# A fused attention, MLP and FP4 feed-forward layer: x tiles normalised later in the queue, weight transposes spread, cast loads moved

**Trace summary.** How to read it: one execution, slowest core, us unless ns; L and a number is a source line. 1 busy time by engine, 2 the same in 40 slices (tenths; PEclk the granted TensorE clock), 3 DMA queues, 4 the chain that set the end, 5 groups by cost and what they waited for, 6 DMA issues and landing times.

```text
span 2156.2 us, 27688 instructions; the slowest of 8 cores (2131.5 to 2156.2 us)
## 1 busy us (share of the span) xinstructions
PE 1906.5 (88%) x9126; PEld 883.9 (41%) x9126; DVE 1654.8 (77%) x2015; ACT 784.4 (36%) x993; POOL 387.2 (18%) x356
## 2 busy tenths in 40 slices
PE   5888897873989889899879799999999999999997
PEld 2433343331434444444334344444444444444443
DVE  3687887763698897888831788889888898988886
ACT  4557774542533424544511122222222222222221
POOL 1262344425423422422400000000000000000000
PEclk9999998986999999999989999999999999999999
DMA  8669776654465474465457833333333332323332
GB/s 285 189 182 247 223 233 184 201 140 143 116 163 160 115 181 127 127 185 150 102 120 148 173 95 82 81 92 91 91 78 88 99 86 72 98 74 82 86 81 66
DMA packets 369374, 287.59 MB, mean 133 GB/s; under 512 B 301136, under 2 KB 310352, under 8 KB 368208
## 3 DMA queue, kind: packets, MB, share of 16 engines
q1 hardware_dynamic: 369232, 285.82, 50.0%
HBM read 153.63 MB, written 59.24 MB: 99 GB/s over the span
## 4 chain that ended last, share of the span: by engine, by line
PE 37%; DVE 19%; issue 18%; DMA 11%; SPq 7%; ACT 4%; POOL 3%; DVEq 0%; ACTq 0%; POOLq 0%
PE PS L953 15%; PE PS L998 9%; PE PS L779 4%; PE PS L736 3%; PE PS L796 3%; DVE q_am L216 3%; DMA xf<-x 3%; DVE xf L225 3%; DMA xf<-w_gate 3%; DVE ob L250 3%; SPq L850 3%; DMA xf<-w_up 2%; DVE xf L971 2%; DMA stg<-qkvT 2%; DVE atz L711 1%
## 5 line engine op out<-in xcount | busy, mean ns | idle before, releaser
L234 ACT ACTIVATE gam<-xf 128x1024 bf16<-128x1024 f32 (+1 forms) x196 | 197.9, 1010 | 615.5 <-DVE xf L225 609.2
L953 PE MATMUL PS<-wu,xqT 128*128 128x512 bf16 (+1 forms) x1536 | 332.6, 372 | 27.1 <-DVE xf L971 21.6
L953 PE MATMUL PS<-wg,xqT 128*128 128x512 bf16 (+1 forms) x1536 | 319.9, 361 | 3.1 <-DVE so L806 3.1
L216 DVE TENSOR_REDUCE q_am<-xf 128x64 f32<-128x1024 f32 (+1 forms) x196 | 227.8, 1162 | 112.3 <-DMA xf<-w_gate 37.8
L566 PE MATMUL PS<-qkvT_s,xn1T 128*128 128x512 bf16 x1024 | 251.1, 401 | 35.6 <-ACT sq L572 19.0
L244 DVE SCALAR_TENSOR_TENSOR xf<-gam,xf 128x1024 f32<-128x1024 bf16 (+1 forms) x196 | 243.3, 1241 | 51.2 <-ACT gam L234 50.9
L779 PE MATMUL PS<-xn2T,c1T_s 128*128 128x512 bf16 x1024 | 238.9, 389 | 22.4 <-DMA xn2T<-xn 19.5
L225 DVE SCALAR_TENSOR_TENSOR xf<-xf,q_rc 128x1024 f32<-128x1024 f32 (+1 forms) x196 | 245.5, 1252 | 2.7 <-issue 0.2
L250 DVE SCALAR_TENSOR_TENSOR ob<-gam,q_sc 128x1024 bf16<-128x1024 bf16 (+1 forms) x196 | 238.5, 1217 | 10.9 <-DMA hqT<-ob 6.4
L796 PE MATMUL PS<-c2T_s,hdd 128*128 128x512 bf16 x1024 | 225.0, 381 | 18.0 <-DVE so L806 16.6
L998 PE MATMUL PS<-wdA,hqT 128*128 128x512 bf16 x1024 | 229.8, 383 | 11.7 <-DMA hqT<-ob 11.7
(11 more groups left out here) (86 smaller groups left out, 1696.0 us busy)
## 6 DMA issues: line engine op xcount, KB each, us to landing
xa<-x SPq DMA_DIRECT2D x38, 512.0 KB, 5.7
xf<-x SPq DMA_DIRECT2D x32, 512.0 KB, 4.3
xr<-x SPq DMA_DIRECT2D x32, 512.0 KB, 4.7
out<-xr SPq DMA_DIRECT2D x31, 512.0 KB, 3.8
stg<-qkvT SPq DMA_DIRECT2D x24, 512.0 KB, 12.0
xx<-x SPq DMA_DIRECT2D x24, 512.0 KB, 5.1
xf<-w_gate SPq DMA_DIRECT2D x22, 512.0 KB, 6.8
xf<-w_up SPq DMA_DIRECT2D x22, 512.0 KB, 5.5
```

The lines of the kernel that those rows point to most:

```text
L216: S.add("v", lambda v: v.tensor_reduce(am, blk(y), AX, op.max, apply_absolute_value=True), waits=[src_ev, opt("q_nq%d" % (k - 3))], ev="q_ ...
L234: S.add("sc", lambda s: s.activation(gam[k % 2][:, 0:W], xf[k % 3][:, 0:W], AF.Abs, scale=BIG), waits=["q_y%d" % k, opt("q_out%d" % (k - 2 ...
L953: S.add("pe", lambda pe, wts=wts, bi=bi, j=j, b0=b0, ic=ic: pe.matmul(bank(b0 + j, GB[bi][1]), xqT[t % 3][:, ic, :], wts[bi][:, ic, :], st ...
```

**Old kernel.**

| what | us |
|---|---|
| time, median of 3 runs (lowest to highest) | 2168.07 (2162.74 to 2169.94) |
| profiled execution, its own time | 2157.68 |
| span of its slowest core | 2156.2 |
| TensorE matmuls busy | 1906.5 (88%) |
| VectorE busy | 1654.8 (77%) |
| ScalarE busy | 784.4 (36%) |
| GpSimd busy | 387.2 (18%) |

**Computes.**

```python
xn = _layernorm(x)
s = _L0_attn_ref(xn, ...)             # linear attention, projection, GELU MLP
g = _silu(_L0_ffn_ref(xn, w_gate, w_up, w_down))
x = x + s * g

def fp4_quant_dequant(x):             # blocks of 16 along the last dim
    xb = x.reshape(shape[:-1] + (shape[-1] // BLOCK, BLOCK))
    scale = jnp.maximum(jnp.max(jnp.abs(xb), axis=-1, keepdims=True) / 6.0, 1e-12)
    xn = xb / scale
    idx = jnp.searchsorted(_MID, jnp.abs(xn))
    return (_GRID[idx] * jnp.sign(xn) * scale).reshape(shape)

def fp4_linear(x, w):
    return jnp.einsum('bsk,nk->bsn', fp4_quant_dequant(x), fp4_quant_dequant(w))

gate = fp4_linear(x, w_gate); y = fp4_linear(x, w_up)
h = jax.nn.silu(gate) * y
return fp4_linear(h, w_down)
```

**Patch.** The normalising activation of an x tile leaves `load_task` and becomes `xn_task`, queued at step 5 of the period (in the last stage after the period of the third hidden task). The 12 block transposes of w_gate and w_up are queued at other places, one per tile or conv step, four of them earlier; six blocks and several work tiles change their memory. In the first stage the load for a weight cast is queued after the second matmul group of the next tile, where it stood right behind the cast.

```diff
         wg = [at("wg%d" % i, [P, 8, GB[i][1]], BF16, o) for i, o in enumerate(
-            [W2, W2 + 8192, W1, W1 + 8192, QZ + 16384, QZ + 0])]
+            [WK + 24576, W2, W1, W1 + 8192, W2 + 16384, WK + 32768])]
         wu = [at("wu%d" % i, [P, 8, GB[i][1]], BF16, o) for i, o in enumerate(
-            [W2 + 16384, W2 + 24576, WK + 36864, WK + 65600, QZ + 8192, QZ + 4096])]
+            [WK + 49152, W2 + 8192, WK + 36864, WK + 65600, W2 + 24576, WK + 57344])]
...
-        def period(a, b, mid):
+        def period(a, b, mid, late_in):
...
                 if n == 1:
                     mid()
+                if n == 5:
+                    late_in()
...
             tk["ev"] = "q_ld%d" % k
+
+        def xn_task(tk):
+
             if tk["tile"] is not None:
+                k = tk["k"]
+                buf = xf[k % 3][:, 0:tk["W"]]
                 t = tk["tile"]
                 S.add("sc", lambda s: s.activation(buf, buf, AF.Identity,
...
-        def both(cur, prev):
+        def both(cur, prev, ahead=None):
...
+            def late_in():
+                if ahead is not None:
+                    xn_task(ahead)
+
...
-                for c in both(cur, prev):
+                for c in both(cur, prev, tasks[i + 1] if i + 1 < len(tasks) else None):
...
+        nl = 2
...
+                if gi == 1 and t > 4:
+                    while nl < min(nw + 2, len(wjobs)):
+                        load_w(nl)
+                        nl += 1
...
                 cast_w(nw)
-                load_w(nw + 2)
                 nw += 1
...
-                  waits=["xq%d" % t, opt("gu%d" % (t - 3)), "xn2T31", "atT31", "gc2", "x2c31"],
+                  waits=["xq%d" % t, opt("gu%d" % (t - 3)), "xn2T30", "xn2T31", "gc2", "x2c31"],
...
                 pump(PC[1] if nxt else PC[0])
+                if not nxt and oc == 1:
+                    gate_block(0, ["s24", "s25"])
+                if not nxt and oc == 4:
+                    up_block(0, ["s26", "atT30", "atT31"])
+                if not nxt and oc == 7:
+                    gate_block(5, ["xcg31"])
+                if not nxt and oc == 10:
+                    up_block(5, ["xn2T28", "xn2T29"])
             for j in range(4 if nxt else 0):
                 turn_xn2(4 * (s + 1) + j)
-            if s + 2 == NS:
-                gate_block(2, ["pj31"])
-                gate_block(3, ["pj31"])
-                up_block(3, ["pj31"])
             if s + 1 == NS:
-                for i in (0, 1):
-                    gate_block(i, ["c1_7_15"])
-                for i in (0, 1):
-                    up_block(i, ["c1_7_15"])
-                gate_block(4, ["c1_7_15"])
+                gate_block(1, ["c1_7_15"])
+                up_block(1, ["c1_7_15"])
             for j in range(4):
...
+                if s + 2 == NS and j == 0:
+                    gate_block(2, ["pj31"])
+                if s + 2 == NS and j == 1:
+                    gate_block(3, ["pj31"])
+                if s + 2 == NS and j == 2:
+                    up_block(3, ["pj31"])
+                if s + 1 == NS and j == 0:
+                    gate_block(4, ["c1_7_15"])
+                if s + 1 == NS and j == 1:
+                    up_block(4, ["c1_7_15"])
...
-        up_block(4, ["c2_31"])
-        gate_block(5, ["c2_31"])
-        up_block(5, ["c2_31"])
...
             run(h_task(t, 2, gu(t, 2)))
+            if xq is not None:
+                xn_task(xq)
             if t >= 1:
                 down(t - 1)
```

More of the change, by code:

```diff
@@ L181, in build @@
         wg = [at("wg%d" % i, [P, 8, GB[i][1]], BF16, o) for i, o in enumerate(
-            [W2, W2 + 8192, W1, W1 + 8192, QZ + 16384, QZ + 0])]
+            [WK + 24576, W2, W1, W1 + 8192, W2 + 16384, WK + 32768])]
         wu = [at("wu%d" % i, [P, 8, GB[i][1]], BF16, o) for i, o in enumerate(
-            [W2 + 16384, W2 + 24576, WK + 36864, WK + 65600, QZ + 8192, QZ + 4096])]
+            [WK + 49152, W2 + 8192, WK + 36864, WK + 65600, W2 + 24576, WK + 57344])]
         wdA = at("wdA", [P, 16, D], BF16, W3)
         wdB = at("wdB", [P, 6, D], BF16, QZ + 24576)
-        xr = [at("xr%d" % i, [P, D], F32, QZ + 36864 + 4096 * i) for i in range(3)]
+        xr = [at("xr%d" % i, [P, D], F32, QZ + o) for i, o in enumerate([36864, 40960, 12288])]
         hob = ob + [at("ob2", [P, D], BF16, WK + 20480)]
-        sg = [at("sg%d" % i, [P, D], F32, WK + 24576 + 4096 * i) for i in range(2)]
-        sd = at("sd", [P, D], F32, WK + 32768)
+        sg = [at("sg%d" % i, [P, D], F32, QZ + 16384 + 4096 * i) for i in range(2)]
+        sd = at("sd", [P, D], F32, WK + 45056)
         xqT = [at("xqT%d" % i, [P, 8, P], BF16, o) for i, o in enumerate(
-            [WK + 22528, WK + 56320, WK + 58368])]
-        hqT = [at("hqT%d" % i, [P, 22, P], BF16, WK + 45056 + 5632 * i) for i in range(2)]
-        sl = [at("sl%d" % i, [P, D], BF16, WK + 60416 + 2048 * i) for i in range(2)]
+            [WK + 22528, QZ + 45056, QZ + 47104])]
+        hqT = [at("hqT%d" % i, [P, 22, P], BF16, QZ + 5632 * i) for i in range(2)]
+        sl = [at("sl%d" % i, [P, D], BF16, WK + 61440 + 2048 * i) for i in range(2)]
         tasks = []
@@ L327, in mid @@
                     coarse(prev["k"], prev["W"])
-            for c in period(a, b, mid):
+            for c in period(a, b, mid, late_in):
                 yield c
@@ L336, in stream @@
             load_task(tasks[0])
+            xn_task(tasks[0])
             prev = None
@@ L964, in gu @@
                                                AF.Silu),
-                  waits=["g%d_%d" % (t, ci), opt("h%d" % (m - 2)), "x2_31"], ev="sg%d" % m)
+                  waits=["g%d_%d" % (t, ci), opt("h%d" % (m - 2)), "c1_7_15"], ev="sg%d" % m)
             S.ev["pf%d" % n] = S.ev["sg%d" % m]
@@ L1007, in down @@
                     sd[:, lo:hi], PS[:, 512 * b0 + lo:512 * b0 + hi], AF.Silu),
-                    waits=["dn%d" % t, opt("o1_%d" % (t - 1)), opt("o2_%d" % (t - 1)), "x2_31"],
+                    waits=["dn%d" % t, opt("o1_%d" % (t - 1)), opt("o2_%d" % (t - 1)), "sst31", "sst30"],
                     ev="sd%d_%d" % (t, lo))
```

**After the run.** Faster: a run takes 4.4% less time than it did.

The changed kernel took 2073.91 us (median; lowest 2067.6) against 2168.53 us before: 0.9559 of it, 95% interval 0.9529 to 0.9589. In some executions the cores of one die show a lower granted clock and the time is longer (2324.49 us in one of four after the change): the ratios and intervals here leave these executions out, the medians do not.

What follows compares the result with a forecast made beforehand. TensorE was taken to set the pace in the last stage, VectorE close behind; earlier, chains from SyncE's queue hold it up. 18 + 11 + 8 + 10 = 47 us off 2168 gave about 2121 us, range 2090 to 2155.

Steps and rivals of the forecast that it cites:

- the three mechanisms: Work moved in the queues: x-tile activations behind their loads, weight transposes three in a row, cast loads holding SyncE.
- The 18 us: Last stage: with the x-tile activation queued five steps later, 18 of TensorE's 21.6 us waiting for VectorE go.
- finds its data landed: Last stage: the x-tile activation, queued five steps later, would find its load already complete; part of the 18 us.
- The 11 us for the stall in the convolutions: Convolutions: one transpose per tile and the later activation save 11 us of TensorE's 13.75 us stall.
- The 8 us at the start of the last stage: Start of last stage: three transposes less take 8 of TensorE's 11.3 us wait for the transposed hidden tile.
- The two transpose terms: Weight transposes: 11 us at the convolution stall and 8 us at the start of the last stage.
- The 10 us for the cast loads: Loads behind SyncE's 67.4 us of cast waits come earlier; TensorE only partly behind them, so 10 us.
- The way to the slower side: Late cast loads and spread transposes cost 3 us in each of 20 tiles, 60 us, ending near 2181; slower 0.06.

Runs made afterwards that it cites:

- run 40: Not a run number: 40 us is what the run gained with only the nine last-stage x-tile activations queued later than in the kernel before, 2123.51 us against 2163.59.

**Why the gain was twice the forecast.**

**The main cause is the order in ScalarE's queue in the last stage.** In nine tiles the normalising activation of an x tile stood behind a load that had only just been issued, and ahead of the Silu that VectorE needed. With that activation alone queued behind the Silu, the kernel took 2123.51 us against 2163.59 (0.9808, interval 0.9778 to 0.9837), 40 of the 95 us, and VectorE's waits for the Silu and TensorE's waits behind them disappeared from the profile.

**The direction was right, and so in the main were the three mechanisms; three of the four terms were sized too small.** The forecast took 18 us for the last-stage tiles, 11 for the stall in the convolutions, 8 for the start of the last stage and 10 for the cast loads: 47 us. Done alone, the last-stage activation gave 40 us, the transposes 31, the cast loads 15 to 17, and the activation of the 23 tiles in the stream 2, which is nothing clear of the scatter.

- The 18 us is the step that failed most: it took the waits that a view names for the price of the stalls. It came from 21.6 us of TensorE waiting for VectorE, cut by a sixth because VectorE still has four tasks in such a tile. TensorE also waited for ScalarE's evictions, from the same cause (5.5 us on that core, 8.5 on the mean of the cores; none with the activation moved). VectorE's four tasks did not hold TensorE: after the full change TensorE had no gap among the x tiles. Above all the forecast counted waits and not the clock behind them. In the 511 us that hold eight of the nine tiles, TensorE needed 42 us more than at the pace of the tiles that follow; 27 us of it was standing and 15 us was slower matmuls, with a granted clock of 0.64 in the 4.1 us behind a stall of 3 us. With the activation moved, the clock in that stretch is 1.00. The term was 40 us and not 18. That the activation "finds its data landed" was not quite so: ScalarE still waited about 30 us for the nine loads where it had waited 100, but nothing that VectorE needed stood behind it.
- The 11 us for the stall in the convolutions, of 13.75 us seen, counted on one transpose per tile and on the later activation together. The activation was not needed. With the transposes spread (and their tiles moved in memory) and nothing else changed, the stall of 13.7 to 15.6 us was gone on all eight cores, and the stretch that holds it fell from 136.6 to 119.3 us: 17 us, nearly all of it standing. The clock is in this one too, for a microsecond or two: 0.55 in the 4.6 us behind the stall. Moving the activation of the 23 stream tiles alone measured 0.9992 (0.9979 to 1.0005), and the full change without that part took 2074.99 us.
- The 8 us at the start of the last stage was right: with the transposes alone that stage fell by 7.6 us, and the wait of 4.1 to 11.3 us for the first transposed hidden tile was gone. The DMA transposes of w_down, which stand ahead of it in SyncE's queue, start 0.3 us behind the first gate matmul where it had been 10 to 15 us. The two transpose terms add up to 25 us in these stages of one execution and to 31 us between the times of the runs, against 19 forecast.
- The 10 us for the cast loads was 15 to 17 us: 2146.55 us with that part alone (0.993, interval 0.9904 to 0.9957), 14 us of it at the end of the first stage. SyncE stood 36.5 us for GpSimd's casts of the second convolution's weights where it had stood 67.4, so the loads queued behind came earlier; VectorE waited 10.6 us for w_up where it had waited 34.1. The Trainium skill (DMA: Bandwidth & Descriptors, section "Anatomy of one DMA — SWDGE (gpsimd) path") says that a DMA's semaphore wait is spent on the issuing sequencer, ahead of dispatch; the trace agrees, with 67.4 us of waiting booked on SyncE's own queue. What the term left out is the pace, as in the first. In the three profiled executions with the cast loads moved TensorE stood 75 to 77 us in the first stage (mean of the cores), in the four without 82 to 87; its matmuls were busy 359 to 360 us against 364 to 371, at a granted clock of 0.950 to 0.954 against 0.927 to 0.948. Standing alone is about the 10 us of the forecast.

**The way to the slower side did not come.** ScalarE does wait longer for cast loads, up to 19.7 us with the cast loads alone moved against at most 2.7 us before, but the stage still ended 14 us earlier. And with the transposes placed between the tiles' stores and loads, TensorE's longest wait from 1010 us to the last stage was 6.0 us on any core after the full change, against 13.7 us and more before.

**What the full change gives back.** Attention and convolution took 8 us longer in the profiled execution. With the stream's activation put back to its early place that stage was 6.2 us shorter and the stretch up to the first gate matmul 6.8 us longer. In that stretch the late activation did what it was meant to do: TensorE stood 1.9 us there, and 7.8 us with the early one (means of the cores). In attention and convolution TensorE stood nearly the same (86.7 and 85.9 us); the other 5.5 us are slower matmuls, at a granted clock of 0.926 against 0.936, most of them on cores 2 and 3. These are single executions, and whether the late activation brought the lower clock is not shown.

**What to carry to other kernels.**

In an in-order queue, an operation on data whose load was just issued belongs behind everything that is already ready: here nine entries in the wrong place cost 40 us. It pays where an engine at its limit waits for what stands behind: the same move for the 23 tiles of the earlier stages measured nothing. Price a stall on TensorE by the pace of its matmuls in a disturbed stretch against an undisturbed one of the same mix, not by the waits the view names: the waits that the forecast priced showed 21.6 us, the pace 42 us, and the run 40. Several long DMA transposes in a row on one issuing queue are one long wait for every load behind them (three took 13.9 us here); one per tile between the tile's own transfers cost nothing that was measured.

**What the runs showed of the hardware that was not expected.**

A stall of TensorE of only 3.07 us was followed by matmuls at a granted clock of 0.64 over 4.1 us, after 13.5 us at 1.00; the stall of 13.75 us in the convolutions was followed by 0.55 over 4.6 us. Behind a gap that both kernels have, between the first and the convolution stage, the clock also came back at different times on different cores of one execution: after the change cores 2 and 3 were granted 0.75 and 0.76 from 410 to 600 us and the six others 0.85 to 0.87, and from 560 to 610 us it was still 0.86 on those two where the others had 0.97 to 1.00. The traces do not show why.
